# First loop of a Perceiver kernel: keys normalised by GpSimd, three PSUM copies and the first state's weight on ScalarE

## The chip, the cores and the metric

One core of a Trainium2 chip runs the whole program in one launch. The metric is device time in microseconds, lower is better: the median of three runs. The core's engines are named as in the profile: PE (TensorE, matrix products; PEld is its weight load), ACT (ScalarE), DVE (VectorE), POOL (GpSimd) and SP (the queue that starts transfers). Each engine works through its own list of instructions in order; semaphores hold an instruction back until another engine has done something.

## The reference

Two layers over `x` (128 sequences, 32 tokens, 256 wide), with a context of 257 rows for each sequence. The first loop, in which the change lies, computes the first layer's cross-attention and state-space block, and from the same context the keys of the second layer's linear attention:

```python
x = x + _L0_xattn_ref(ctx_1024, _layernorm(x), L0_xattn_wq, L0_xattn_wk, L0_xattn_wv)
x = x + _L0_attn_ref(_layernorm(x), ...)      # selective scan, 512 channels, 16 states
...
# selective scan, every token:
h = h * jnp.exp(A * d_t[..., None]) + (x_t * d_t)[..., None] * B_mat
y_t = h @ c0                                  # c0 = C_mat[0]
# second layer, keys of the linear attention:
x = jax.nn.relu(x) + EPS; x = x / scale
x_norm = jnp.linalg.norm(x, axis=-1, keepdims=True)
xp = x ** 3
return xp / jnp.linalg.norm(xp, axis=-1, keepdims=True) * x_norm
```

So each key row is cubed and multiplied by the quotient of two norms, and the 16 states of a channel, each a scan over the tokens, are summed with a weight per channel and state.

## The kernel before, in words

`main1` is the first loop. A step G takes a group of four sequences (128 token rows) through attention and keys (stage A, group G), finishes the keys of the group before (stage C) and, four steps later, takes one block of 128 channels of four groups through the scan (stage J, and stage Z for what is left of it one step on). Steps 5 to 31 have all four stages. Every fourth step, step G with G % 4 = 0, and the one behind it also hold an output projection on PE (`pe_out`), and the step with G % 4 = 3 the next queries. The order on each engine is written out by hand in `pe_step`, `act_step`, `pool_step` and `dve_step`; nothing reorders it.

Keys: PE multiplies (`pe_keys`), DVE takes the product out of PSUM into a ring of six tiles (`kcube`, L1056), ACT squares it and sums the squares (L783), POOL makes the cube (L921), ACT squares and sums the cube (L790). For each pair of sequences POOL then makes the quotient of norms (`pool_ratio`, L911 and L915, into `rk`), and ACT multiplies the cubes by it in place (`act_normalise`, L801, four instructions of 128x256). PE uses them in `pe_gram` and `pe_key_sums`.

Scan: for each of eight pairs q of states ACT makes the decays (`act_decay`, L761, two `abuf` tiles in turn) and DVE scans (`dve_scan`, L1024). Pairs 1 to 5 are weighed by ACT (`act_weigh`, L770) and added by POOL (`pool_add`, L928 for pair 1 and L931 for the others); pair 4's and 5's sums, and the last sum `pool_join` (L936), come one step later. DVE then adds POOL's sum to its own (L1142) and goes on, in this order, with the scan of the next block's pair 0:

```python
dve.wait_ge(S["pacc_done"], NSUM * (Z + 1))
dve.tensor_tensor(yg[:, Z % CB, :], yg[:, Z % CB, :], yac[:, 0, :], ALU.add).then_inc(S["y_summed"], 1)
```

The first state of pair 0 is weighed by PE: a product with a diagonal matrix (`pe_states`, L640) into PSUM, one step after its scan. Three more results leave PSUM by copies of DVE: the turned probabilities `pT` (L1106), the turned attention output `oT` (L1149) and the key sums `kse` (L1193).

Of the kernel before, what the change touches and what calls it, by code (L numbers as in the profile page):

```python
# [34 lines left out]
BY_PE = tuple(q for q in range(NPAIR) if q not in BY_POOL and q not in BY_DVE)  # L35
NPE = len(BY_PE)
# [88 lines left out]
def big_home(v, k):  # L125
# [11 lines left out]
    ("rinv_ready", NG), ("y_state", NACC * NG), ("scan_done", NST * NG), ("decay_ready", NST * NG), ("y_full", NPE * NG))  # L137
# [3 lines left out]
def loop1_tiles(sb):  # L141

    m_qk = sb("m_qk", [P, DC, D])
    wv = sb("wv", [P, DC, D])
    w_k = sb("w_k", [P, DC, D])
    wv1 = sb("wv1", [P, DC, D])
    kbias = sb("kbias", [P, 2, D], BF16)
    ones_b = sb("ones_b", [P, P], BF16)
    epi = sb("epi", [P, D])
    left_n = [sb(f"left_n{i}", [P, D]) for i in range(2)]  # L150
    pairmask = sb("pairmask", [P, 2])
    kcube = [sb(f"kcube{i}", [P, 2, D]) for i in range(RING)]
# [31 lines left out]
    diag = sb("diag", [P, CB, P])  # L184
# [31 lines left out]
def prologue1(nc, a, v, sem):  # L216
    (ident, isp, nhalf, roots, ones, kv_all, ks_all, m_qk, wv, w_k, wv1, w_pT, w_oT, kbias, ones_b, epi, bout, cols, a_neg,
     w_st, d_vec, b_x, b_gh, db_x, left_n, pairmask, diag, abuf, gL, gP, yg, qT, delta, dx) = (v[k] for k in (
        "ident isp nhalf roots ones kv_all ks_all m_qk wv w_k wv1 w_pT w_oT kbias ones_b epi bout cols a_neg "
        "w_st d_vec b_x b_gh db_x left_n pairmask diag abuf gL gP yg qT delta dx").split())  # L220
# [16 lines left out]
    v["in_mask"], v["in_w"], v["s_left"], v["s_diag"] = in_mask, in_w, s_left, sem("pro_diag")  # L237
# [211 lines left out]
def main1(nc, a, v, prep):  # L449
    (ident, ones, nhalf, roots, kv_all, ks_all, cx, cT, m_qk, wv, w_k, wv1, w_pT, w_oT, kbias, ones_b, epi, bout, a_neg, w_st, d_vec,  # L450
     b_x, b_dl, b_gh, db_x, left_n, pairmask, diag, kcube, ksq, junk, s26, rat, rk, Gs, kvt, kse, xcur, xT, qT, bst, mv0, mv1,
# [3 lines left out]
            "b_x b_dl b_gh db_x left_n pairmask diag kcube ksq junk s26 rat rk Gs kvt kse xcur xT qT bst mv0 mv1 "  # L455
# [103 lines left out]
    def pe_scores(pe, G):  # L559
        pe.wait_ge(S["cT_in"][G % 2], 16 * (G // 2 + 1))  # L560
        if G % SG == 0:
            pe.wait_ge(S["pj_act"], act_took("q", 2 * (G // SG) + 1))
        if G >= 2:
            pe.wait_ge(S["kse_ready"], G - 1)
        if G:
            pe.wait_ge(S["p_ready"], G)
        for dc in range(DC):
            for b in range(GB):
                t0 = (G % SG * GB + b) * T
                last = pe.matmul(ps_s[b * T:(b + 1) * T, 0:L], qT[:, dc, t0:t0 + T], cT[G % 2][:, b, dc, :],  # L570
                                 start=(dc == 0), stop=(dc == DC - 1), skip_group_check=True)
        last.then_inc(S["s_full"], 1)
# [59 lines left out]

    def pe_states(pe, J, q):
        k = BY_PE.index(q)
        if k == 0 and J == 0:
            pe.wait_ge(v["s_diag"], CB)
        pe.wait_ge(S["scan_done"], NST * J + 2 * q + 1)
        if J:
            pe.wait_ge(S["y_read"], J)
        pe.matmul(ps_y[:, :], diag[:, J % CB, :], pe_home(J, q)[:, 0, :], start=True, stop=True).then_inc(S["y_full"], 1)  # L640
# [23 lines left out]
    def pe_step(pe, G):  # L664
# [19 lines left out]
        A, C, J, Z, g, sc = at(G - 1)  # L684
        if J is not None:
            pe_states(pe, J, 0)
        A, C, J, Z, g, sc = at(G)
# [60 lines left out]
    def pe_home(J, q):  # L748
        return gL[0]

# [42 lines left out]
    def act_normalise(act, G, pair):  # L793
        k = 2 * G + pair
        act.wait_ge(S["rk_ready"], k + 1)
        act.wait_ge(S["s6_ready"], 2 * (k + 1))
        for i in range(2):
            N = G * GB + 2 * pair + i
            t = kcube[N % RING]
            for j in range(2):  # L800
                last = act.activation(t[:, j, :], t[:, j, :], ACT.Copy, scale=rk[k % 2][:, 2 * i + j:2 * i + j + 1])  # L801
            last.then_inc(S["kn_ready"], 1)

    def act_gram(act, G, b):
# [4 lines left out]
        act.activation(Gs[:, :, b, :], b3(ps_g, DC), ACT.Copy).then_inc(S["gs_ready"], 1)  # L809

# [6 lines left out]
    def act_step(act, G):  # L817
# [31 lines left out]
        if C is not None:  # L849
            act_gram(act, C, 1)  # L850
            act_normalise(act, C, 1)
# [64 lines left out]

    def pool_cube(pool, G, b):
# [20 lines left out]
    def pool_step(pool, G):  # L938
# [58 lines left out]
    def dve_scan(dve, J, q):  # L997
# [67 lines left out]
    def dve_step(dve, G):  # L1065
# [120 lines left out]
        if C is not None:  # L1186
# [15 lines left out]

    def dve_diagonals(dve):
        n = 2 * BY_PE[0]
        for cb in range(CB):
            dve.tensor_scalar(diag[:, cb, :], ident[:, :], w_st[:, cb, n:n + 1], None, ALU.mult).then_inc(v["s_diag"], 1)

    with nc.Block() as block:
# [43 lines left out]
        def _(dve):  # L1252
            dve_stats0(dve, 0)
            dve.wait_ge(v["in_mask"], 32)
            for G in range(-1, STEPS + 1):
# [7 lines left out]
                if G == 2:  # L1263
                    dve_diagonals(dve)
# [934 lines left out]
```

## Time and profile before

| | |
|---|---|
| three runs | 1789.62 us median, 1785.12 to 1793.94 |
| span of the profiled execution | 1792.2 us (its time beside the span is not given) |
| first loop | about the first 1100 us |
| 400 to 700 us: busy PE, DVE, ACT, POOL | 291.79, 286.43, 287.39, 214.25 us of 300 |
| granted TensorE clock there | 1.00 of full speed |

The profile is one execution on the chip. Its page gives busy time by engine; the timeline lists instructions by start time, in microseconds from the span's start, with the idle time before them in brackets and what ended it; groups of instructions give a count, the busy time and the mean of one in nanoseconds. Busy PE is modelled, since matrix products overlap.

### The profile page before, as it was taken

What the parts mean: (1) busy time and instruction counts of PE and PEld (TensorE: products, weight loads), DVE (VectorE), ACT (ScalarE), POOL (GpSimd) and SP (SyncE); (2) the same over time, 40 slices, a digit from 0 to 9 for tenths busy, and PEclk for the clock granted to TensorE, in tenths of its full rate; (3) what the DMA queues carried; (4) which work ended last, traced back from release to release, by engine and by line L of the source; (5) the groups of instructions that cost most, each with busy time, mean ns of one, the idle gap of its engine ahead of it and who ended that gap; (6) DMA issues with size and microseconds to landing.
All of it is one profiled execution on the core that took longest, in us unless ns stands there. A gap on an engine that the chain in (4) does not pass through costs nothing. (4 is left out here: it accounts for less than half of the span.)

```text
span 1792.2 us, 41870 instructions
## 1 busy us (share of the span) xinstructions
PE 1626.6 (91%) x13936; PEld 1117.8 (62%) x13967; DVE 1510.3 (84%) x2798; ACT 1498.2 (84%) x3471; POOL 1204.1 (67%) x1430
## 2 busy tenths in 40 slices
PE   7999999999999999999999853779999999999974
PEld 4666566565665666566565521557777777777752
DVE  5439999999999999999999999556888888888853
ACT  4569999999999999999999968136888888888864
POOL 2537767677676776767767654177888888878752
PEclk9999999999999999999999966898999999999976
DMA  9413122122231321223122130000000000000000
GB/s 261 133 63 118 54 85 99 54 101 83 72 111 54 107 77 60 100 77 107 54 68 81 48 117 0 15 12 8 17 18 12 17 15 15 15 15 15 12 7 13
DMA packets 54227, 107.11 MB, mean 60 GB/s; under 512 B 8401, under 2 KB 30929, under 8 KB 49233
## 3 DMA queue, kind: packets, MB, share of 16 engines
q1 hardware_dynamic: 54096, 105.51, 18.0%
q8 instruction: 66, 1.08, 0.2%
q14 instruction: 65, 0.52, 0.1%
HBM read 96.97 MB, written 8.52 MB: 59 GB/s over the span
## 5 line engine op out<-in xcount | busy, mean ns | idle before, releaser
L761 ACT ACTIVATE abuf<-delta,cols 128x496 f32<-128x496 f32 x512 | 331.2, 705 | 4.1 <-DVE yac L1024 3.0
L931 POOL TENSOR_TENSOR yac<-yac,gP 128x1024 f32<-128x1024 f32 x128 | 302.8, 2365 | 33.3 <-ACT gP L770 31.7
L1024 DVE TENSOR_TENSOR_SCAN gP<-abuf,ps_s 128x512 f32<-128x512 f32 x256 | 296.3, 1201 | 0.4 <-POOL yac L931 0.4
L582 PE MATMUL ps_kv<-w_k,cT 128*128 128x256 f32 x1024 | 255.4, 392 | 0.0
L594 PE MATMUL ps_kv<-kcube,cx 128*128 128x256 f32 x1024 | 249.3, 386 | 0.6 <-ACT kcube L801 0.5
L651 PE MATMUL ps_kv<-hT,w_pT 128*128 128x512 f32 x384 | 190.9, 621 | 45.3 <-ACT delta L846 35.9
L921 POOL TENSOR_TENSOR kcube<-kcube,ksq 128x512 f32<-128x512 f32 x128 | 166.1, 1298 | 93.7 <-ACT ksq L783 93.7
L594 PEld LDWEIGHTS ps_kv<-kcube,cx 128*128 128x128 f32 x1024 | 190.5, 191 | 58.9 <-issue 28.7
L582 PEld LDWEIGHTS ps_kv<-w_k,cT 128*128 128x128 f32 x1024 | 184.1, 190 | 49.1 <-issue 29.2
L770 ACT ACTIVATE gP<-gP,cols 128x512 f32<-128x512 f32 x256 | 170.2, 717 | 0.0
L911 POOL TENSOR_TENSOR rat<-s,roots 128x8 f32<-128x8 f32 x64 | 105.9, 1655 | 93.8 <-ACT junk L790 93.8
L1024 DVE TENSOR_TENSOR_SCAN gL<-abuf,ps_s 128x512 f32<-128x512 f32 x128 | 148.7, 1203 | 1.7 <-ACT abuf L761 1.6
L651 PEld LDWEIGHTS ps_kv<-hT,w_pT 128*128 128x128 f32 x384 | 70.4, 196 | 113.9 <-issue 49.8
L1599 PE MATMUL ps_t<-pjT,gT 128*128 128x256 f32 x512 | 119.5, 387 | 0.0
L801 ACT ACTIVATE kcube<-kcube,rk 128x256 f32<-128x256 f32 x256 | 109.2, 508 | 4.1 <-POOL rk L915 4.1
L1599 PEld LDWEIGHTS ps_t<-pjT,gT 128*128 128x128 f32 x512 | 95.7, 191 | 24.2 <-issue 11.9
L783 ACT ACTIVATE ksq<-kcube 128x256 f32<-128x256 f32 x256 | 103.5, 409 | 8.2 <-DVE kcube L1056 8.2
L790 ACT ACTIVATE junk<-kcube 128x256 bf16<-128x256 f32 x256 | 103.9, 411 | 4.6 <-POOL kcube L921 4.6
L1056 DVE TENSOR_TENSOR kcube<-ps_kv,epi 128x512 f32<-128x512 f32 x128 | 87.2, 681 | 24.1 <-PE ps_kv L582 24.1
L809 ACT ACTIVATE Gs<-ps_kv 128x512 f32<-128x512 f32 x128 | 75.3, 588 | 22.4 <-PE ps_kv L594 22.4
L1939 DVE TENSOR_TENSOR kTm<-kTe,mask 128x1024 f32<-128x1024 f32 x32 | 50.4, 1574 | 29.8 <-ACT kTe L1769 29.8
L1024 DVE TENSOR_TENSOR_SCAN gV<-abuf,ps_s 128x512 f32<-128x512 f32 x64 | 74.4, 1204 | 0.3
(327 smaller groups left out, 4056.0 us busy)
## 6 DMA issues: line engine op xcount, KB each, us to landing
cT<-in_h_ctxT SPq DMA_DIRECT2D x32, 1028.0 KB, 7.4
cx<-in_ctx SPq DMA_DIRECT2D x32, 1024.0 KB, 5.4
xT<-in_h_xT SPq DMA_DIRECT2D x8, 512.0 KB, 3.7
xcur<-in_x SPq DMA_DIRECT2D x32, 128.0 KB, 2.1
left_n<-in_ctx SPq DMA_DIRECT2D x128, 32.0 KB, 1.9
x_mid<-xb SPq DMA_DIRECT2D x16, 256.0 KB, 2.4
x_c<-x_mid SPq DMA_DIRECT2D x32, 128.0 KB, 2.0
out<-y SPq DMA_DIRECT2D x32, 128.0 KB, 1.7
```

The lines of the kernel that those rows point to most:

```text
L582: last = pe.matmul(bank[:, j * D:(j + 1) * D], cT[G % 2][:, b, dc, j * P:(j + 1) * P], w_k[:, dc, :], start=False, stop=(dc == DC - 1), sk ...
L594: last = pe.matmul(ps_g[:, dc * D:(dc + 1) * D], cx[G % 2][:, b, j, dc * P:(dc + 1) * P], kcube[N % RING][:, j, :], start=(j == 0), stop=( ...
L651: last = pe.matmul(ps_p, w_pT[:, dc, r * P:(r + 1) * P], hT[s % 2][:, dc, :], start=(dc == 0), stop=(dc == DC - 1))
L761: act.activation(abuf[q % 2][:, i, :].rearrange("p (b t) -> p b t", t=T)[:, :, 1:T], delta[J % 2][:, :].rearrange("p (b t) -> p b t", t=T) ...
L770: last = act.activation(t[:, i, :], t[:, i, :], ACT.Copy, scale=w_st[:, J % CB, 2 * q + i:2 * q + i + 1])
L790: last = act.activation(junk[:, j, :], kcube[N % RING][:, j, :], ACT.Square, accum_out=s26[p][:, 4 + 2 * k + j:5 + 2 * k + j])
L801: last = act.activation(t[:, j, :], t[:, j, :], ACT.Copy, scale=rk[k % 2][:, 2 * i + j:2 * i + j + 1])
L911: pool.tensor_tensor(rat[p][:, :], s26[p][:, :], roots[:, :], ALU.pow).then_inc(S["rat_ready"], 1)
L921: pool.tensor_tensor(t[:, :, :], t[:, :, :], ksq[:, :, :], ALU.mult).then_inc(S["k3_ready"], 1)
L931: pool.tensor_tensor(yac[:, :, :], yac[:, :, :], pool_home(q)[:, :, :], ALU.add).then_inc(S["pacc_done"], 1)
L1024: dve.tensor_tensor_scan(dst[:, i, :], abuf[q % 2][:, i, :], ps_u[:, :], 0.0, ALU.mult, ALU.add).then_inc(S["scan_done"], 1)
L1599: last = pe.matmul(ps_c1[:, 0:D], gT[:, f, :], W["pjT"][:, f, :], start=(f == 0), stop=(f == FC - 1))
```

## The change

POOL takes over the normalisation (`pool_normalise`, behind each `pool_ratio`); ACT takes over the copies of `pT`, `oT` and `kse` and the first state's weight, which it writes into the PSUM tile `ps_y`; the diagonal tiles and PE's product with them go. Two waits of PE are added because the readers of a PSUM bank have changed engine.

```diff
@@ pe_scores
         if G >= 2:
             pe.wait_ge(S["kse_ready"], G - 1)
+            pe.wait_ge(S["kvt_ready"], G - 1)
@@ pe_finish
         pe.wait_ge(S["gs_ready"], GB * (G + 1))
+        pe.wait_ge(S["kse_ready"], G + 1)
@@
-    def pe_states(pe, J, q):
...
-        pe.matmul(ps_y[:, :], diag[:, J % CB, :], pe_home(J, q)[:, 0, :], start=True, stop=True).then_inc(S["y_full"], 1)
+    def act_first_state(act, J):
+        n = 2 * FIRST
+        act.wait_ge(S["scan_done"], NST * J + n + 1)
+        if J:
+            act.wait_ge(S["y_read"], J)
+        act.activation(ps_y[:, :], gL[0][:, 0, :], ACT.Copy, scale=w_st[:, J % CB, n:n + 1]).then_inc(S["y_full"], 1)
@@
-    def act_normalise(act, G, pair):
...
-                last = act.activation(t[:, j, :], t[:, j, :], ACT.Copy, scale=rk[k % 2][:, 2 * i + j:2 * i + j + 1])
-            last.then_inc(S["kn_ready"], 1)
+    def act_probabilities(act, A):
+        act.wait_ge(S["pT_full"], A + 1)
...
+        act.activation(pT[:, :], ps_m[:, 0:2 * P], ACT.Copy).then_inc(S["pT_ready"], 1)
+    def act_attended(act, A):
+        act.wait_ge(S["oT_full"], A + 1)
...
+        act.activation(oT[:, :, :], b3(ps_m[:, 0:D], DC), ACT.Copy).then_inc(S["oT_ready"], 1)
+    def act_key_sums(act, C):
+        act.wait_ge(S["kse_full"], C + 1)
...
+        act.activation(kse[:, :], ps_f[:, D:2 * D], ACT.Copy).then_inc(S["kse_ready"], 1)
@@
+    def pool_normalise(pool, G, pair):
+        k = 2 * G + pair
+        pool.wait_ge(S["rk_ready"], k + 1)
+        pool.wait_ge(S["s6_ready"], 2 * (k + 1))
+        for i in range(2):
+            N = G * GB + 2 * pair + i
+            t = kcube[N % RING]
+            for j in range(2):
+                last = pool.tensor_scalar(t[:, j, :], t[:, j, :], rk[k % 2][:, 2 * i + j:2 * i + j + 1], 1.0, ALU.mult, ALU.mult)
+            last.then_inc(S["kn_ready"], 1)
@@ pool_step
             pool_ratio(pool, C, 1)
+            pool_normalise(pool, C, 1)
...
             pool_ratio(pool, A, 0)
+            pool_normalise(pool, A, 0)
@@ dve_step
-            dve.tensor_copy(pT[:, :], ps_m[:, 0:2 * P]).then_inc(S["pT_ready"], 1)
...
-            dve.tensor_copy(oT[:, :, :], b3(ps_m[:, 0:D], DC)).then_inc(S["oT_ready"], 1)
...
-            dve.tensor_copy(kse[:, :], ps_f[:, D:2 * D]).then_inc(S["kse_ready"], 1)
```

POOL, one step of the loop in the program before, from the sum of pair 4 (`gP2`) to the second cube of the group (`kcube5`):

```order
L931 TENSOR_TENSOR yac<-yac,gP2 128x1024
L911 TENSOR_TENSOR rat1<-s26_1,roots 128x8
L915 TENSOR_TENSOR rk1<-rat1 128x4
L921 TENSOR_TENSOR kcube4<-kcube4,ksq 128x512
L931 TENSOR_TENSOR yac<-yac,gP0 128x1024
L936 TENSOR_TENSOR yac<-yac 128x512
L921 TENSOR_TENSOR kcube5<-kcube5,ksq 128x512
```

And in the changed program:

```order
L945 TENSOR_TENSOR yac<-yac,gP2 128x1024
L914 TENSOR_TENSOR rat1<-s26_1,roots 128x8
L918 TENSOR_TENSOR rk1<-rat1 128x4
L928 TENSOR_SCALAR kcube2<-kcube2,rk1 128x256 x2
L928 TENSOR_SCALAR kcube3<-kcube3,rk1 128x256 x2
L935 TENSOR_TENSOR kcube4<-kcube4,ksq 128x512
L945 TENSOR_TENSOR yac<-yac,gP0 128x1024
L950 TENSOR_TENSOR yac<-yac 128x512
L935 TENSOR_TENSOR kcube5<-kcube5,ksq 128x512
```

Four normalising instructions stand between the quotient and the cube, the sum of pair 5 (`gP0`) and the joining sum. The other pair's four stand in the same way behind its quotient, ahead of the sum of pair 1.

ACT, the place of the first normalisation, before (`gP` is pair 5's weighing, `junk` the squares of the cube, `dx` the scan's direct term):

```order
L770 ACTIVATE gP<-gP,cols 128x512 x2
L809 ACTIVATE Gs<-ps_kv 128x2x256
L801 ACTIVATE kcube<-kcube,rk 128x256 x4
L790 ACTIVATE junk,s_0<-kcube 128x256 x2
L859 ACTIVATE dx<-ps_kv,db_x,cols 128x512
```

And in the changed program:

```order
L762 ACTIVATE gP<-gP,cols 128x512 x2
L790 ACTIVATE Gs<-ps_kv 128x2x256
L796 ACTIVATE pT<-ps_m 128x256
L782 ACTIVATE junk,s_0<-kcube 128x256 x2
L859 ACTIVATE dx<-ps_kv,db_x,cols 128x512
```

The copy of `pT` stands where the four multiplications stood. ACT further on in the same step, changed program:

```order
L802 ACTIVATE oT<-ps_m 128x256
L875 ACTIVATE gate<-ps_kv,cols 128x512
L782 ACTIVATE junk,s_0<-kcube 128x256 x2
L745 ACTIVATE abuf<-delta,cols 128x16x31 x2
L755 ACTIVATE ps_t<-gL,cols 128x512
L762 ACTIVATE yac<-yac,cols 128x512 x2
L790 ACTIVATE Gs<-ps_kv 128x2x256
L808 ACTIVATE kse<-ps_c 128x256
```

Of these `oT`, `ps_t` (the first state) and `kse` are new, and four multiplications that stood where `kse` stands are gone.

## Rows read from the trace of the kernel before

**Rows 1.** Page: the span; busy us (share of it) and instructions by engine
```profile
span 1792.2 us, 41870 instructions
...
PE 1626.6 (91%) x13936; PEld 1117.8 (62%) x13967; DVE 1510.3 (84%) x2798; ACT 1498.2 (84%) x3471; POOL 1204.1 (67%) x1430
```
**Rows 2.** Timeline of ACT (start us, us, instruction), pair 4's weighing in five steps
```profile
497.73 1.33 ACT L770 ACTIVATE gP<-gP,cols 128x512 f32<-128x512 f32 x2
...
530.23 1.32 ACT L770 ACTIVATE gP<-gP,cols 128x512 f32<-128x512 f32 x2
...
563.41 1.32 ACT L770 ACTIVATE gP<-gP,cols 128x512 f32<-128x512 f32 x2
...
594.40 1.33 ACT L770 ACTIVATE gP<-gP,cols 128x512 f32<-128x512 f32 x2
...
626.25 1.32 ACT L770 ACTIVATE gP<-gP,cols 128x512 f32<-128x512 f32 x2
```
**Rows 3.** Timeline of ACT inside the third of these steps
```profile
570.52 1.70 ACT L801 ACTIVATE kcube<-kcube,rk 128x256 f32<-128x256 f32 x4
...
573.57 0.78 ACT L859 ACTIVATE dx<-ps_kv,db_x,cols 128x512 f32<-128x512 f32 x1 [0.55 <-issue]
...
591.60 0.41 ACT L790 ACTIVATE junk<-kcube 128x256 bf16<-128x256 f32 x1
```
**Rows 4.** Timeline of DVE in the same step
```profile
574.42 0.69 DVE L1142 TENSOR_TENSOR yg<-yg,yac 128x512 f32<-128x512 f32 x1
...
577.32 0.40 DVE L1149 COPY oT<-ps_m 128x256 f32<-128x256 f32 x1
577.63 0.68 DVE L1153 SCALAR_TENSOR_TENSOR yg<-gate,yg 128x512 f32<-128x512 f32 x1
...
586.63 0.15 DVE L1177 TENSOR_SCALAR ve<-mv 128x1 f32<-128x1 f32 x1
```
**Rows 5.** Timeline of PE, and of DVE, around the second output projection
```profile
528.32 3.62 PE L661 MATMUL ps_kv<-w_oT,yg 128*128 128x256 f32 x16
...
531.97 0.69 DVE L1063 TENSOR_TENSOR xb<-xb,ps_kv 128x512 f32<-128x512 f32 x1 [1.03 <-PE ps_kv L661]
```
**Rows 6.** Timeline of POOL in the third step
```profile
564.81 2.36 POOL L931 TENSOR_TENSOR yac<-yac,gP 128x1024 f32<-128x1024 f32 x1
...
568.92 0.20 POOL L915 TENSOR_TENSOR rk<-rat 128x4 f32<-128x4 f32 x1
569.08 1.28 POOL L921 TENSOR_TENSOR kcube<-kcube,ksq 128x512 f32<-128x512 f32 x1
...
572.76 1.27 POOL L936 TENSOR_TENSOR yac<-yac 128x512 f32<-128x512 f32 x1
576.41 1.27 POOL L921 TENSOR_TENSOR kcube<-kcube,ksq 128x512 f32<-128x512 f32 x1 [2.38 <-ACT ksq L783]
...
586.86 0.23 POOL L964 TENSOR_TENSOR nbias<-mv,nhalf 128x1 f32<-128x1 f32 x1 [1.80 <-DVE ve L1177]
...
590.15 1.26 POOL L921 TENSOR_TENSOR kcube<-kcube,ksq 128x512 f32<-128x512 f32 x1
```
**Rows 7.** Groups (count, busy us, mean ns), ACT and PE, 400 to 1000 us
```profile
L824 ACT ACTIVATE hT<-ps_m 128x256 f32<-128x256 f32 x19 | 7.0, 369 | 3.2 <-PE ps_m L682 3.2
...
L640 PE MATMUL ps_t<-gL,diag 128*128 128x512 f32 x38 | 19.5, 594 | 0.0
```
**Rows 8.** Groups of POOL over the whole span: 128x256 with two inputs and with one
```profile
L958 POOL TENSOR_TENSOR xb<-xcur,bout 128x256 f32<-128x256 f32 x32 | 23.5, 734 | 0.0
...
L1836 POOL COPY x4b<-x 128x256 f32<-128x256 f32 x32 | 12.7, 398 | 3.5 <-issue 3.5
```
**Rows 9.** Line L1136 (ns min/median/max), and timeline of POOL and DVE at one instance
```profile
L1136 DVE SCALAR_TENSOR_TENSOR kv_all<-kvt,pairmask,kv_all x32: 343/347/1130, 75.4 to 1046.4; 128x128 f32<-128x128 f32 x32
...
507.10 1.27 POOL L936 TENSOR_TENSOR yac<-yac 128x512 f32<-128x512 f32 x1
...
507.89 0.64 DVE L1136 SCALAR_TENSOR_TENSOR kv_all<-kvt,pairmask,kv_all 128x128 f32<-128x128 f32 x1
```

More of the change, by code:

```diff
@@ L34 @@
 BY_DVE = (6, 7)
-BY_PE = tuple(q for q in range(NPAIR) if q not in BY_POOL and q not in BY_DVE)
-NPE = len(BY_PE)
+FIRST = 0
 NADD = len(BY_POOL)
@@ L136 @@
         "k_full kf_ready s2_ready k3_ready s6_ready kn_ready g_full gs_ready").split()) + (("x_bst", 2 * NG), ("x_rstd", 2 * NG), ("mx_ready", 2 * NG),
-    ("rinv_ready", NG), ("y_state", NACC * NG), ("scan_done", NST * NG), ("decay_ready", NST * NG), ("y_full", NPE * NG))
+    ("rinv_ready", NG), ("y_state", NACC * NG), ("scan_done", NST * NG), ("decay_ready", NST * NG), ("y_full", NG))
 def loop1_tiles(sb):
@@ L183, in loop1_tiles @@
     db_x = sb("db_x", [P, CB])
-    diag = sb("diag", [P, CB, P])
     xb = [sb(f"xb{i}", [P, SG, D]) for i in range(2)]
@@ L217, in prologue1 @@
     (ident, isp, nhalf, roots, ones, kv_all, ks_all, m_qk, wv, w_k, wv1, w_pT, w_oT, kbias, ones_b, epi, bout, cols, a_neg,
-     w_st, d_vec, b_x, b_gh, db_x, left_n, pairmask, diag, abuf, gL, gP, yg, qT, delta, dx) = (v[k] for k in (
+     w_st, d_vec, b_x, b_gh, db_x, left_n, pairmask, abuf, gL, gP, yg, qT, delta, dx) = (v[k] for k in (
         "ident isp nhalf roots ones kv_all ks_all m_qk wv w_k wv1 w_pT w_oT kbias ones_b epi bout cols a_neg "
-        "w_st d_vec b_x b_gh db_x left_n pairmask diag abuf gL gP yg qT delta dx").split())
+        "w_st d_vec b_x b_gh db_x left_n pairmask abuf gL gP yg qT delta dx").split())
     ps_t, ps_c2, ps_s, ps_m, vleft = v["ps_t"], v["ps_c2"], v["ps_s"], v["ps_m"], v["vleft_dram"]
@@ L236, in prologue1 @@
     s_set, s_act, s_dve, s_own, s_pe, s_pool, s_left = (sem(f"pro_{n}") for n in "set act dve own pe pool left".split())
-    v["in_mask"], v["in_w"], v["s_left"], v["s_diag"] = in_mask, in_w, s_left, sem("pro_diag")
+    v["in_mask"], v["in_w"], v["s_left"] = in_mask, in_w, s_left
     S, cT, cx, xT, xcur = (v[k] for k in "sems cT cx xT xcur".split())
@@ L450, in main1 @@
     (ident, ones, nhalf, roots, kv_all, ks_all, cx, cT, m_qk, wv, w_k, wv1, w_pT, w_oT, kbias, ones_b, epi, bout, a_neg, w_st, d_vec,
-     b_x, b_dl, b_gh, db_x, left_n, pairmask, diag, kcube, ksq, junk, s26, rat, rk, Gs, kvt, kse, xcur, xT, qT, bst, mv0, mv1,
+     b_x, b_dl, b_gh, db_x, left_n, pairmask, kcube, ksq, junk, s26, rat, rk, Gs, kvt, kse, xcur, xT, qT, bst, mv0, mv1,
      ve0, ve1, rstd0, rstd1, nbias, mx, negm, rsum, rinv, pr, pT, o_sb, oT, lnh, xb, hT, delta, dx, gate, abuf, gL, gV, gP, yac, yg) = (
@@ L454, in main1 @@
             "ident ones nhalf roots kv_all ks_all cx cT m_qk wv w_k wv1 w_pT w_oT kbias ones_b epi bout a_neg w_st d_vec "
-            "b_x b_dl b_gh db_x left_n pairmask diag kcube ksq junk s26 rat rk Gs kvt kse xcur xT qT bst mv0 mv1 "
+            "b_x b_dl b_gh db_x left_n pairmask kcube ksq junk s26 rat rk Gs kvt kse xcur xT qT bst mv0 mv1 "
             "ve0 ve1 rstd0 rstd1 nbias mx negm rsum rinv pr pT o_sb oT lnh xb hT delta dx gate abuf gL gV gP yac yg").split())
@@ L631, in pe_sums @@
         last.then_inc(S["kst_full"], 1)
-    def pe_states(pe, J, q):
[L634 to L639, printed above, removed]
-        pe.matmul(ps_y[:, :], diag[:, J % CB, :], pe_home(J, q)[:, 0, :], start=True, stop=True).then_inc(S["y_full"], 1)
     def pe_project(pe, kind, J):
@@ L683, in pe_step @@
             last.then_inc(S["hT_full"], 1)
[L684 to L687, printed above, removed]
         if C is not None:
@@ L745, in pe_step @@
             pe_sums(pe, C)
-    def pe_home(J, q):
-        return gL[0]
     def pool_home(q):
@@ L791, in act_square @@
             last.then_inc(S["s6_ready"], 1)
-    def act_normalise(act, G, pair):
[L794 to L800, printed above, removed]
-                last = act.activation(t[:, j, :], t[:, j, :], ACT.Copy, scale=rk[k % 2][:, 2 * i + j:2 * i + j + 1])
-            last.then_inc(S["kn_ready"], 1)
     def act_gram(act, G, b):
@@ L809, in act_gram @@
         act.activation(Gs[:, :, b, :], b3(ps_g, DC), ACT.Copy).then_inc(S["gs_ready"], 1)
+    def act_probabilities(act, A):
+        act.wait_ge(S["pT_full"], A + 1)
+        if A:
+            act.wait_ge(S["pv_full"], A)
+        act.activation(pT[:, :], ps_m[:, 0:2 * P], ACT.Copy).then_inc(S["pT_ready"], 1)
+    def act_attended(act, A):
+        act.wait_ge(S["oT_full"], A + 1)
+        if A:
+            act.wait_ge(S["o_full"], A)
+        act.activation(oT[:, :, :], b3(ps_m[:, 0:D], DC), ACT.Copy).then_inc(S["oT_ready"], 1)
+    def act_key_sums(act, C):
+        act.wait_ge(S["kse_full"], C + 1)
+        if C:
+            act.wait_ge(S["kst_full"], C)
+        act.activation(kse[:, :], ps_f[:, D:2 * D], ACT.Copy).then_inc(S["kse_ready"], 1)
     def act_query(act, s, ec):
@@ L850, in act_step @@
             act_gram(act, C, 1)
-            act_normalise(act, C, 1)
+        if A is not None:
+            act_probabilities(act, A)
         if A is not None:
@@ L868, in act_step @@
             act_decay(act, J, 2)
+        if A is not None:
+            act_attended(act, A)
+        if J is not None:
             act.wait_ge(S["pj_full"], filled("gate", J))
@@ L876, in act_step @@
             act_decay(act, J, 3)
+            act_first_state(act, J)
             act_weigh(act, J, 1)
@@ L879, in act_step @@
             act_gram(act, C, 3)
-        if A is not None:
-            act_normalise(act, A, 0)
+            act_key_sums(act, C)
         if g == SG - 1 and sc < NS - 1:
@@ L1004, in dve_scan @@
                 dve.wait_ge(S["y_read"], J)
-        elif q in BY_PE:
-            k = BY_PE.index(q)
-            dst = pe_home(J, q)
+        elif q == FIRST:
+            dst = gL[0]
             if J:
@@ L1026, in dve_weigh_first @@
     def dve_weigh_first(dve, Z):
-        n = 2 * BY_PE[0] + 1
+        n = 2 * FIRST + 1
         dve.wait_ge(S["y_full"], Z + 1)
         dve.wait_ge(S["scan_done"], NST * Z + n + 1)
-        dve.scalar_tensor_tensor(out=ps_y[:, :], in0=pe_home(Z, BY_PE[0])[:, 1, :], scalar=w_st[:, Z % CB, n:n + 1], in1=ps_y[:, :],
+        dve.scalar_tensor_tensor(out=ps_y[:, :], in0=gL[0][:, 1, :], scalar=w_st[:, Z % CB, n:n + 1], in1=ps_y[:, :],
                                  op0=ALU.mult, op1=ALU.add).then_inc(S["y_state"], 1)
@@ L1201, in dve_step @@
             dve_keys(dve, A, 3)
[L1203 to L1206, printed above, removed]
     with nc.Block() as block:
@@ L1262, in _ @@
                     dve.wait_ge(v["s_left"], 16 * (2 + HH))
-                if G == 2:
-                    dve_diagonals(dve)
             prep.thresholds(dve)
```

9 lines of the change are left out of this document (removed).

## The prediction

> **What bounds the kernel now.** I read the page first, for the span and the four engines: all are busy for two thirds of the span or more, and none all the time [rows 1], so the answer lies in how they wait for each other in the first loop. Next the timeline of ACT, for the length of a step: the weighing of pair 4 marks it. Four steps in a row take 32.50, 33.18, 30.99 and 31.85 us, together 128.52 [rows 2]; the pattern repeats every four steps. Then one step without an output projection, the third. The reader is to see that ACT is packed there: its only gap is 0.55 us ahead of `dx` [rows 3]. So is DVE, which reaches the sum with `yac` at 574.42, only 0.39 us after POOL's joining sum ends at 572.76 + 1.27 = 574.03 [rows 4, 6]. In the longer steps PE sets the pace: DVE waits 1.03 us for the output projection [rows 5]. POOL has gaps of 2.38 and 1.80 us in the step [rows 6], but both lie behind the place where the first new work goes.
>
> So three engines are nearly in balance, and POOL, the one with room, has its room elsewhere than where room is needed.
>
> **The change, part by part.** *ACT.* Eight multiplications a step go; four take 1.70 us, so 3.4 us a step [rows 3]. Three copies from PSUM come; the same form, `hT`, takes 0.37 us [rows 7], so at most 1.1. The first state's weighing is one instruction of the kind of which two take 1.32 [rows 2], so 0.66; its output in PSUM is the one thing no row shows, and I keep 0.6 to 0.8. ACT has 1.6 us a step less.
>
> *DVE.* Three copies of 0.40 us go, 577.63 - 577.32 = 0.31 each from start to start, so 0.93 a step [rows 4].
>
> *PE.* The diagonal product goes: 19.5 us in 600 us, in 19 steps, 1.03 us a step [rows 7]. The two added waits are for results that ACT or DVE has ready several microseconds before PE comes to them, so I cost them at nothing; were the cover gone, scores and the products behind them would wait on PE.
>
> *POOL.* Eight multiplications of 128x256 come. Rows bound one: 0.398 us for a copy with one input, 0.734 for a sum with two [rows 8]; below the copy there is no reason to go, since the same data is read and written. The new form reads one tensor and a scalar per partition and multiplies twice. I take 0.50, nearer to the one-input row. The second four follow ratio 2 and lie ahead of pair 1's sum: 2.0 us, where the 1.80 us gap ahead of `nbias` follows [rows 6], so that gap hides nearly all of them. The first four have no gap behind them. They delay the cube, for which ACT waits; pair 5's sum; the joining sum, for which DVE waits; and behind DVE's sum stand all its scans.
>
> So I follow the new path once round, from one weighing of pair 4 to the next, in the third step. (1) Weighing to POOL's sum of pair 4: 564.81 - 563.41 = 1.40 [rows 2, 6]. (2) To the first cube: 569.08 - 564.81 = 4.27 [rows 6]. (3) The multiplications wait for `rk`, which ends at 569.12: with the 0.08 us that the latency from DVE's `ve` (586.78) to `nbias` (586.86) shows [rows 4, 6], and a margin, 0.14 more than the cube did. Then 4 x 0.50 = 2.00. (4) Cube to joining sum: 572.76 - 569.08 = 3.68 [rows 6]. (5) Joining sum and its signal: 1.27 + 0.08 = 1.35. (6) DVE from its sum to the end of `ve`: 586.78 - 574.42 = 12.36, less the `oT` copy, 0.31: 12.05 [rows 4]. DVE is packed there, so this is work. (7) To `nbias` 0.08, from there over pair 2's sum to the third cube 590.15 - 586.86 = 3.29 [rows 6]. (8) That cube, on which ACT's squares wait: 1.26 + 0.04 = 1.30 (before, ACT came to it 0.19 us later than it ended: 591.60 against 591.41 [rows 3, 6]). (9) ACT from those squares to pair 4's weighing: 594.40 - 591.60 = 2.80 [rows 2, 3]. Together 30.36 us without the multiplications, 32.36 with them. Before, this path was shorter than ACT's and DVE's own work; now it is longer. One thing more: DVE's L1136 reads two SBUF tiles, and when it was issued inside a POOL sum it took 0.64 us instead of 0.35 and ended 0.16 us after that sum [rows 9]. It will now fall inside pair 5's sum, and the joining sum follows it; I add 0.1. The step becomes 32.46 us.
>
> In the first two steps PE's output projections still hold: PE needs (by my estimate, with 0.2 us of the diagonal product's gain left behind its wait for ACT's `pT`, and DVE's and ACT's savings of about 0.3 and 0.4 behind it) 64.7 us for the two, against 65.68 [rows 2]; two rounds of the path are 64.92, so the path decides there also. Four steps take 4 x 32.46 = 129.84 instead of 128.52: 0.33 us more a step. Steps 5 to 31 are such steps, 27 of them: +8.9 us. In the steps ahead of them and behind them scan or keys are missing and POOL has room; I cost them at nothing, give or take 3 us. 1792.2 + 8.9 = 1801 on the profiled execution's span [rows 1]; that lies 0.14% over the median of the runs, so 1798.6 there. I say 1799. ACT's 1.6 us turn into its wait for the cube, DVE's 0.9 into its wait for the joining sum.
>
> **The rivals.** *The forecast* (POOL's path decides, 0.52). With 0.40 us for one multiplication the path is 32.06 us, PE holds the first two steps at 64.7, and the four take 128.8: +2 us, 1792. With 0.60 it is 32.86: +20 us, 1809.
>
> *DVE is also blocked at its sum* (0.20). DVE's sum with `yac` reads two SBUF tiles, as L1136 does. POOL's second cube waits for ACT's squares; they now follow the first cube by 0.05 us, two squares of 0.80, and 576.41 - 573.57 = 2.84 from `dx` on [rows 3, 6], 3.7 together; the joining sum ends 3.68 - 1.28 + 1.27, also 3.7, after the first cube does [rows 6]. If the cube starts first, by less than 0.1 us, DVE's sum waits for most of its 1.27 us, some 1.05: 33.5 us a step, +37 us, 1826; if in half the steps, about 1812. For it: L1136's 0.64 and its longest, 1.13 us [rows 9]. Against it: the order is a dead heat, and in the second step DVE comes later. The Trainium skill (SBUF — State Buffer, Who interferes with whom) says that a VectorE instruction with two SBUF inputs and a GpSimd one that reads SBUF exclude each other, the second to issue waiting until the first is done. By that rule this rival's 1826 comes out whenever POOL is first, and the trace agrees at L1136.
>
> *The multiplication costs as much as a sum* (0.12). 4 x 0.234 more: 33.4 us a step, +34 us, 1824. For it: two multiplications for each element. Against it: it reads one tensor.
>
> *The relief comes through* (0.12, the other side). If POOL's four hide in its gaps, the loop shortens by what the least relieved engine gives, DVE's 0.93 us a step: 27 x 0.93 = 25 us, 1765. It decides from the point at which the four end within the 0.39 + 0.31 us that the joining sum has; the copy row's 0.398 for one speaks against it. Half of it, by a path shorter than I read, gives 1777.
>
> *No difference that has one cause* (0.04): about 1790.
>
> **How the numbers follow.** A difference of 0.5%, 9 us, is about what a measurement of this kernel can tell. Faster by more: 0.12, the relief. Slower by more, above 1798.6: the blocked sum 0.20, the dear multiplication 0.12 and the half of the forecast with more than about 0.50 us for one, 0.25: 0.57. Within: 0.31. The range leaves 0.1 on each side: from 1785, between the relief and the forecast's low end, to 1827, just over the two dear cases.
>
> **What would show it.** Right: in the third kind of step, ACT's squares of the cube wait for POOL's cube by 1 to 2.5 us; DVE waits about 2 us for `yac` at its sum; a step of about 32.4 us in all four places; the new multiplication at 0.45 to 0.55 us. Blocked: DVE's sum at more than 1 us instead of 0.69. Wrong: the four steps together below 128 us, or POOL's path with a gap between the multiplications and the joining sum.

## The result: 1.85% slower, by a block between two engines that the forecast had held for the less likely case

The changed kernel takes 1822.36 us (median of four runs, 1818.51 to 1825.25), the kernel before 1789.17 beside it: a ratio of 1.0185, interval 1.0159 to 1.0212. The forecast was 1799 us, +9; the measured difference is +33, inside the range and on the forecast's side, but three and a half times its size. What happened is the rival "DVE is also blocked at its sum", forecast at 1826, in three steps of four.

The page of the changed kernel (span, then busy time by engine; it answers to [rows 1]):

```profile
span 1822.9 us, 41825 instructions
...
PE 1606.3 (88%) x13872; PEld 1107.5 (61%) x13903; DVE 1520.5 (83%) x2698; ACT 1445.1 (79%) x3343; POOL 1321.2 (72%) x1686
```

PE and ACT are relieved (1606.3 and 1445.1 us against 1626.6 and 1498.2) and POOL has 117 us more, as the change says. DVE is the row to stop at: it has 100 instructions less and yet 10 us more of busy time. Work was taken from it, and something makes the rest longer.

Then the length of a step. The start of the probabilities `pr` on ACT marks step 4 and step 31 in both kernels (minimum, median and longest duration in ns, then first and last start in us). Before:

```profile
L831 ACT ACTIVATE pr<-ps_c,negm,rstd x28: 549/557/567, 117.8 to 981.1; 128x257 f32<-128x257 f32 x28
```

And in the changed kernel:

```profile
L830 ACT ACTIVATE pr<-ps_c,negm,rstd x28: 547/554/562, 118.4 to 1006.5; 128x257 f32<-128x257 f32 x28
```

The 27 steps from step 4 to step 31 take 863.3 us before and 888.1 after: +24.8 of the profiled execution's +30.7. Most of the rest, 5.4 us, lies between step 31 and POOL's first `x_p` at the start of the second loop (162.5 us before, 167.9 after). What follows differs by 0.1 us.

Four steps in the changed kernel, by pair 4's weighing on ACT (start, duration; it answers to [rows 2]):

```profile
511.18 1.32 ACT L762 ACTIVATE gP<-gP,cols 128x512 f32<-128x512 f32 x2
...
544.36 1.32 ACT L762 ACTIVATE gP<-gP,cols 128x512 f32<-128x512 f32 x2
...
576.53 1.32 ACT L762 ACTIVATE gP<-gP,cols 128x512 f32<-128x512 f32 x2
...
609.71 1.32 ACT L762 ACTIVATE gP<-gP,cols 128x512 f32<-128x512 f32 x2
...
642.88 1.32 ACT L762 ACTIVATE gP<-gP,cols 128x512 f32<-128x512 f32 x2
```

They are 33.18, 32.17, 33.18 and 33.17 us. The two without an output projection were 30.99 and 31.85 before [rows 2]; they grew by 2.2 and 1.3. The two with one were 65.68 together and are 65.35. From here on a step's length is taken from one start of `pr` to the next, which moves only the boundary inside that pair: by it the four are 33.25, 32.43, 30.99 and 31.85 us before and 33.45, 31.90, 33.18 and 33.17 in the changed kernel.

The POOL timeline of the third of these steps (start, duration, instruction, in brackets idle time before it and what ended it; it answers to [rows 6]):

```profile
582.04 0.20 POOL L918 TENSOR_TENSOR rk<-rat 128x4 f32<-128x4 f32 x1
582.34 1.85 POOL L928 TENSOR_SCALAR kcube<-kcube,rk 128x256 f32<-128x256 f32 x4
584.15 1.28 POOL L935 TENSOR_TENSOR kcube<-kcube,ksq 128x512 f32<-128x512 f32 x1
585.38 2.38 POOL L945 TENSOR_TENSOR yac<-yac,gP 128x1024 f32<-128x1024 f32 x1
587.84 1.28 POOL L950 TENSOR_TENSOR yac<-yac 128x512 f32<-128x512 f32 x1
589.11 1.27 POOL L935 TENSOR_TENSOR kcube<-kcube,ksq 128x512 f32<-128x512 f32 x1
595.63 1.66 POOL L914 TENSOR_TENSOR rat<-s,roots 128x8 f32<-128x8 f32 x1 [5.25 <-ACT junk L782]
```

And the DVE timeline beside it (it answers to [rows 4]):

```profile
586.61 1.29 DVE L1147 SCALAR_TENSOR_TENSOR kv_all<-kvt,pairmask,kv_all 128x128 f32<-128x128 f32 x1
589.22 1.71 DVE L1153 TENSOR_TENSOR yg<-yg,yac 128x512 f32<-128x512 f32 x1 [1.31 <-POOL yac L950]
590.85 2.32 DVE L1039 TENSOR_TENSOR_SCAN gL<-abuf,ps_s 128x512 f32<-128x512 f32 x2
```

Here is the whole result. POOL is busy without a gap from the quotient to the second cube. DVE waits 1.31 us for the joining sum, and with the 0.94 us by which `kv_all` was blocked under pair 5's sum (1.29 instead of 0.35) that is about the 2 us of the forecast; then its own sum takes 1.71 us where it took 0.69 [rows 4], because POOL's second cube had started 0.11 us ahead of it (589.11 against 589.22). The sum ends 0.55 us after the cube does (589.22 + 1.71 = 590.93 against 590.38), about its own length: it did its work after the cube, not beside it. Behind it stand the scans, and ACT, which needs them, waits:

```profile
585.46 0.42 ACT L782 ACTIVATE junk<-kcube 128x256 bf16<-128x256 f32 x1 [1.46 <-POOL kcube L935]
...
592.09 0.71 ACT L745 ACTIVATE abuf<-delta,cols 128x496 f32<-128x496 f32 x1 [1.38 <-DVE gL L1039]
...
606.89 0.42 ACT L782 ACTIVATE junk<-kcube 128x256 bf16<-128x256 f32 x1 [0.94 <-POOL kcube L935]
```

These are ACT's three waits of over half a microsecond in the step: two for POOL's cubes, where the forecast put them, and one for DVE's scan, which is the block's mark. How often it happens is one row of the line's durations:

```profile
L1153 DVE TENSOR_TENSOR yg<-yg,yac x32: 683/1706/1722, 160.5 to 1153.8; 128x512 f32<-128x512 f32 x32
```

21 of the 32 sums take over 1.3 us. Of the eleven that escape, the last five have no cube beside them, as the keys are done by then; the other six are those of the second step with a projection, as the rival's "against" had it. POOL there:

```profile
555.67 1.29 POOL L950 TENSOR_TENSOR yac<-yac 128x512 f32<-128x512 f32 x1
558.64 1.27 POOL L935 TENSOR_TENSOR kcube<-kcube,ksq 128x512 f32<-128x512 f32 x1 [1.68 <-ACT ksq L775]
```

DVE is late behind the projection, ACT's `dx` waits for it and comes late, and with it the squares and the cube, which starts 1.58 us after the sum (557.06).

### The profile page after: what moved, and what is told of

Read it like the earlier page. It is cut to its first block and busy times, and to the rows that moved or that the text cites. A ratio compares the mean times of both kernels' runs of the same rounds, so it can differ in the third digit from the quotient of the medians.

```text
span 1822.9 us, 41825 instructions
## 1 busy us (share of the span) xinstructions
PE 1606.3 (88%) x13872; PEld 1107.5 (61%) x13903; DVE 1520.5 (83%) x2698; ACT 1445.1 (79%) x3343; POOL 1321.2 (72%) x1686
## 5 line engine op out<-in xcount | busy, mean ns | idle before, releaser
L745 ACT ACTIVATE abuf<-delta,cols 128x496 f32<-128x496 f32 x512 | 334.9, 702 | 42.7 <-DVE gL L1039 39.5
L928 POOL TENSOR_SCALAR kcube<-kcube,rk 128x256 f32<-128x256 f32 x256 | 118.3, 482 | 6.3
L1814 POOL TENSOR_TENSOR kTm<-kTe,mask 128x1024 f32<-128x1024 f32 x32 | 64.3, 2008 | 15.1 <-ACT kTe L1765 15.1
```

The costliest lines, as they stand in the source:

```text
L928: last = pool.tensor_scalar(t[:, j, :], t[:, j, :], rk[k % 2][:, 2 * i + j:2 * i + j + 1], 1.0, ALU.mult, ALU.mult)
```

## Experiments

Two theories stood after this. **Theory 1**: the rise has two parts, POOL's longer path (about 0.3 us a step, the forecast) and the block of DVE's sum by POOL's second cube (about 1 us in three of four steps). **Theory 2**: the sum is long for another reason, and POOL's path alone, dearer than I priced it, makes the step. All ratios below are to the kernel before, on the same chip.

### cube_waits: the second cube waits until DVE's sum is done

The changed kernel, with one wait more on POOL. The cube is merely late, nothing is left out.

```diff
+            if Z is not None:
+                pool.wait_ge(S["y_summed"], Z + 1)
             pool_cube(pool, A, 1)
```

> The changed kernel, but GpSimd's second cube of a group waits until VectorE has done its sum with yac, so the two never overlap. Theory 1 (most of the loss is VectorE's sum being shut out by the cube that starts with it, 1.71 us instead of 0.69): the sum goes back to about 0.7 us, three of four steps shorten from 33.2 to about 32.2 us, the run to about 1802 us, ratio 1.005 to 1.010. Theory 2 (the longer chain through the multiplications alone costs it, the overlap is hidden): no change, ratio 1.018 or a little more, since a wait is added.

Measured: 1805.56 us, 1.0085 (1.0061 to 1.0110). POOL's two rows and DVE's row at the place, in the third kind of step:

```profile
578.35 1.28 POOL L950 TENSOR_TENSOR yac<-yac 128x512 f32<-128x512 f32 x1
580.50 1.27 POOL L935 TENSOR_TENSOR kcube<-kcube,ksq 128x512 f32<-128x512 f32 x1 [0.87 <-DVE yg L1155]
```

```profile
579.73 0.69 DVE L1155 TENSOR_TENSOR yg<-yg,yac 128x512 f32<-128x512 f32 x1 [1.31 <-POOL yac L950]
```

The sum starts the same 0.10 us after the joining sum ends (578.35 + 1.28 = 579.63) and takes 0.69 us again. Steps: 33.24, 31.85, 32.16, 32.15 us. From step 4 to step 31 the loop takes 872.1 us, 8.8 more than before and 16.0 less than the changed kernel. An idle POOL made the kernel faster. So the block is worth some 16 us here, and what is left is the size that I had forecast for POOL's path, +8.9. Theory 2 is out.

### sum_from_psum: DVE's sum with one input in SBUF instead of two

A wait could help for another reason. Here the cube may overlap the sum freely, but the last weighing leaves its result in PSUM, so that the sum reads one tile of SBUF only.

```diff
-            dve.scalar_tensor_tensor(out=yg[:, Z % CB, :], in0=gV[k][:, i, :], scalar=w, in1=ps_y[:, :],
+            dve.scalar_tensor_tensor(out=ps_y[:, :], in0=gV[k][:, i, :], scalar=w, in1=ps_y[:, :],
...
-            dve.tensor_tensor(yg[:, Z % CB, :], yg[:, Z % CB, :], yac[:, 0, :], ALU.add).then_inc(S["y_summed"], 1)
+            dve.tensor_tensor(yg[:, Z % CB, :], ps_y[:, :], yac[:, 0, :], ALU.add).then_inc(S["y_summed"], 1)
```

> The changed kernel, but VectorE's last weighing stays in PSUM and the sum reads PSUM and yac, so that it has one SBUF input instead of two; order and times of issue stay. Theory 1, with two SBUF inputs as the cause: the sum takes about 0.75 us although the cube still starts with it, the step is about 32.2 us, ratio 1.005 to 1.010. Rival (anything that overlaps a GpSimd cube is slowed): the sum still takes 1.7 us, ratio 1.018.

Measured: 1805.61 us, 1.0093 (1.0069 to 1.0118). DVE and POOL at the place:

```profile
579.33 0.69 DVE L1153 TENSOR_TENSOR yg<-ps_t,yac 128x512 f32<-128x512 f32 x1 [1.29 <-issue]
```

```profile
577.97 1.27 POOL L950 TENSOR_TENSOR yac<-yac 128x512 f32<-128x512 f32 x1
579.24 1.27 POOL L935 TENSOR_TENSOR kcube<-kcube,ksq 128x512 f32<-128x512 f32 x1
```

(ACT's first state, which writes the same PSUM tile, now waits for the sum.) The cube starts 0.09 us ahead of the sum, as in the changed kernel, runs right over it, and the sum takes 0.69 us. Two inputs in SBUF are what makes it wait. The Trainium skill (SBUF — State Buffer, Who interferes with whom) says that a VectorE instruction with two SBUF inputs and a GpSimd instruction that reads SBUF exclude each other, and that one with a single SBUF input, outside the two-port modes, does not; the trace agrees in both halves: 1.71 us with two, 0.69 with one, under the same cube.

### normalise_alone: before, with only the normalisation on POOL

> The kernel before with one part of the change: the normalisation on GpSimd; copies and first state stay on VectorE and TensorE. Theory 1 (GpSimd's chain and the shut-out sum decide): VectorE keeps its oT copy in the chain, 0.3 us, so a step of about 33.5 us, ratio 1.018 to 1.025. Theory 3 (the copies and the first state on ScalarE cost the time): ratio about 1.00 or below, as ScalarE has 3.4 us less a step.

The edit is the two calls of `pool_normalise` in place of ACT's; the copies stay on DVE, the diagonal product on PE. Measured: 1809.16 us, 1.0115 (1.0087 to 1.0142), below what theory 1 had and above what theory 3 had: both missed. For theory 1 the reason is the same race, lost by the other side. POOL and DVE:

```profile
582.69 1.28 POOL L933 TENSOR_TENSOR yac<-yac 128x512 f32<-128x512 f32 x1
584.13 1.76 POOL L918 TENSOR_TENSOR kcube<-kcube,ksq 128x512 f32<-128x512 f32 x1 [0.16 <-ACT ksq L783]
```

```profile
584.08 0.69 DVE L1141 TENSOR_TENSOR yg<-yg,yac 128x512 f32<-128x512 f32 x1 [1.31 <-POOL yac L933]
```

ACT's squares end later relative to the joining sum, so the cube waits 0.16 us for them; the sum starts 0.05 us ahead of the cube and takes 0.69, and now it is the cube that is long, 1.76 us instead of 1.28. A long cube costs the step little: the third step takes 32.46 us. The line's durations show the tie:

```profile
L1141 DVE TENSOR_TENSOR yg<-yg,yac x32: 678/692/1709, 158.2 to 1143.6; 128x512 f32<-128x512 f32 x32
```

Two of the 32 sums take 1.71 us all the same, and their two steps take 33.48 and 33.49 us where the other steps of the third kind take 32.45 to 32.49: the block's price once more, inside one kernel. Which engine is shut out is decided in the third step by 0.05 us one way, in the changed kernel by 0.11 the other. What tips it can be read from the two traces, though no run isolates it: with the `pT` copy still on DVE, the product `ps_s` ends there at 581.20, and ACT's `dx` starts at 581.28, 0.25 us after the start of the record ahead of it (581.03); in the changed kernel DVE's product ends at 585.66, well ahead, and `dx` follows the record ahead of it by 0.09 us (586.18, 586.27). The 0.16 us between the two is what the cube lacks. Read so, relieving DVE of a copy made ACT's squares, and so the cube, early enough to shut DVE out.

### rest_alone: the change without the normalisation on POOL

> The changed kernel with both normalisations back on ScalarE, so the other parts of the change alone. Theory 1: GpSimd's chain is as before, no shut-out; ScalarE has about 1.4 us a step more than before, so steps of about 32 us in the light places, VectorE and TensorE each 0.9 less: ratio 0.995 to 1.008. Theory 3: the loss stays, ratio 1.015 or more.

The changed kernel with both normalisations back on ACT. Measured: 1818.44 us, 1.0155 (1.0123 to 1.0186): a miss of theory 1, by which I had expected about no change; it is what theory 3 said here, though theory 3 failed in normalise_alone. ACT then has the three copies and the first state on top of all it had. Busy us of the engines (PE, PEld, DVE, ACT, POOL) from 400 to 700 us:

```profile
400.00:700.00 300.00, 281.05 (x1708) 183.33 (x1708) 276.98 (x398) 289.91 (x738) 205.69 (x172) 0.99 0.25 83
```

DVE falls from 286.43 us to 276.98 and ACT is the fullest. PE's and DVE's longest waits from 400 to 1000 us (sum, times, longest):

```profile
PE ps_m L673 <- ACT lnh L917: 17.0, 10, 1.7
PE ps_m L685 <- ACT pr L841: 8.6, 9, 1.0
PE ps_kv L642 <- ACT hT L834: 7.5, 4, 1.9
```

```profile
DVE kvt L1209 <- PE ps_c L607: 13.9, 9, 2.7
DVE gL L1052 <- ACT abuf L745: 8.1, 13, 0.6
```

PE waits for ACT, and DVE for both (its wait for `ps_c` was 9.3 us before). Alone, each half of the change costs: 1.15% and 1.55%. Together they cost 1.85%, less than the sum. That fits the one half's relieving ACT, which the other loads, but no run isolates it.

### first_state_alone: only the first state's weight moves to ACT

> The kernel before with one part of the change: the first state weighed by ScalarE, no diagonal product. Theory A (the first state on ScalarE costs what ScalarE and the last steps, which have scans alone, cannot hide): the light step, packed on ScalarE but for 0.55 us, grows from 30.9 to 31.0 to 31.6 us, the steps with output projections shorten by up to 0.9, and the last steps, 4 us longer together in all kernels run so far that have it, stay so: ratio 1.000 to 1.008. Theory B (the last steps are longer for another part of the change): the last steps as before, ratio 0.992 to 1.000.

Before, with the diagonal product replaced by ACT's weighing. Measured: 1796.24 us, 1.0033 (1.0011 to 1.0054): the ratio as theory A had it, its parts not, as the light step did not grow and the steps with projections did not shorten. The instruction takes 0.68 us (mean of 19 in the changed kernel from 400 to 1000 us; the forecast had 0.66), and PE's 1.03 us a step [rows 7] bring nothing: the steps are 33.28, 32.93, 30.91 and 31.91 us, the 27 steps 867.3 against 863.3. The one that clearly grew is the second with a projection, by half a microsecond, a little less than ACT was given.

### second_pair_on_act: the four multiplications without a gap go back to ACT

The changed kernel, with the normalisation that stands ahead of the cube and the joining sum back on ACT; the other four multiplications, those with POOL's 1.8 us gap behind them, stay on POOL.

```diff
+        if C is not None:
+            act_normalise(act, C, 1)
...
             pool_ratio(pool, C, 1)
-            pool_normalise(pool, C, 1)
```

> The changed kernel, but the multiplications that stand ahead of the cube, the sum of pair 5 and the joining sum go back to ScalarE; the other pair's stay on GpSimd. Theory 1 (GpSimd's chain is made long by the first four alone): VectorE no longer waits for the joining sum, the light step is bound by ScalarE's own work, about 30.4 us, no shut-out; ratio 0.988 to 1.000. Rival (eight multiplications on GpSimd are too many wherever they stand, or ScalarE's new work costs as in the rest alone): ratio 1.008 or more.

Measured: 1785.00 us, 0.9979 (0.9968 to 0.9990). Steps: 33.25, 31.80, 30.38, 31.64 us. In the third, DVE has no idle time of over 0.10 us, and these rows say what its step is made of:

```profile
566.74 0.69 DVE L1159 SCALAR_TENSOR_TENSOR kv_all<-kvt,pairmask,kv_all 128x128 f32<-128x128 f32 x1
567.39 0.69 DVE L1165 TENSOR_TENSOR yg<-yg,yac 128x512 f32<-128x512 f32 x1
...
570.24 0.84 DVE L1171 SCALAR_TENSOR_TENSOR yg<-gate,yg 128x512 f32<-128x512 f32 x1
571.01 2.32 DVE L1051 TENSOR_TENSOR_SCAN yac<-abuf,ps_s 128x512 f32<-128x512 f32 x2
```

The copies took 0.93 us off DVE. `kv_all` now falls inside POOL's joining sum (566.01 to 567.29) and takes 0.65 us from start to start, where it took 0.26 (574.16 to 574.42 before), and `yg<-gate,yg`, which starts inside the second cube (569.26 to 570.54), 0.77 instead of 0.60 (577.63 to 578.23 before). So 0.56 of the 0.93 is given back to these two, 0.37 stays; the step was 30.8 to 31.0 before and is 30.38. The 27 steps take 854.0 us, 9.3 less than before; of that the time shows some 3.

### second_pair_state_on_pe: and the first state back on PE

> second_pair_on_act with the first state's weight put back on PE (diagonal product, as before): what is left of the change is the second four multiplications on GpSimd, and the three PSUM copies on ScalarE. Theory (the gain of second_pair_on_act comes from DVE's 0.93 us a step, and the state's move to ScalarE is worth something only where PE sets the step): the light step stays 30.3 to 30.7 us, the sum stays 0.69, the step behind the first projection goes back from 31.8 to 32.2 to 32.5; ratio 0.997 to 1.003, at or above second_pair_on_act's 0.9979. Rival (ScalarE sets the light step there; it is relieved of 0.66 us): the light step falls below 30.2 and the ratio is below 0.996.

Measured: 1774.37 us, 0.9915 (0.9891 to 0.9938): the fastest kernel of the study, 0.8% faster than before, and both theories missed. The steps are 33.24, 31.78, 30.38 and 31.64 us, the same as in second_pair_on_act to 0.02: neither does PE's product cost the step behind the projection anything, nor does ACT's relief shorten the light one.

```profile
L847 ACT ACTIVATE pr<-ps_c,negm,rstd x28: 547/558/565, 114.3 to 968.4; 128x257 f32<-128x257 f32 x28
```

968.4 - 114.3 = 854.1 us for the 27 steps, against 863.3 before: 9.2 of the 14.9 us by which its profiled execution is shorter. Ahead of step 4 it is 3.5 us shorter, from step 31 to the second loop 2.7. Against second_pair_on_act the traces differ by 5.8 us, none of it in the 27 steps: 1.4 ahead of them, 2.1 behind them, 2.4 in the second loop, whose code is the same and which took between 644.3 and 651.6 us in all these profiles. The timed difference between the two is 10.6 us. The profiled execution here is the slowest of the four, 4.7 us above their median (1779.09 against 1774.37), so the rest of the difference lies in executions that left no trace, and its cause stays open.

### first_pair_on_pool: before, with only those other four multiplications on POOL

> The kernel before with only the four multiplications behind the other quotient (those ahead of pair 1's sum) moved from ScalarE to GpSimd; nothing else changes. Theory (GpSimd's gap of 1.8 us there hides them, DVE sets the light step): steps within 0.2 us of before (33.2, 32.4, 30.9, 31.9), ratio 0.996 to 1.003, and ScalarE's 1.7 us turn into waits. Rival (ScalarE sets the light step, which its one gap of 0.55 us before would say): the light step falls by 0.3 us or more, ratio 0.990 to 0.996. Rival (the gap is too small): nbias and what follows come later, the light step grows by 0.2 us or more, ratio above 1.004.

Measured: 1788.48 us, 0.9999 (0.9986 to 1.0013). POOL's wait at the place, and ACT's new one (400 to 1000 us):

```profile
POOL nbias L974 <- DVE ve L1187: 10.0, 18, 0.7
```

```profile
ACT junk L790 <- POOL kcube L930: 15.7, 10, 1.6
```

The wait for `ve` was 36.9 us in 18 places and is 10.0: the gap hid the 1.85 us, as the forecast said. ACT is 1.7 us a step lighter and the steps are unchanged (33.25, 32.42, 30.79, 31.98), so ACT, for all its full rows [rows 3], did not set them. For the light one second_pair_on_act shows that DVE did: there DVE's copies are gone while ACT has gained about as much as it lost, and the step falls to 30.38. ACT relieved further in second_pair_state_on_pe leaves it there.

### scan_first and scan_first_psum: DVE's sum behind its next scan

The changed kernel with the scan of pair 0 ahead of the sum, so that the sum no longer holds the scans; the second run also takes the sum's input from PSUM, as above.

```diff
+        if J is not None:
+            dve_scan(dve, J, 0)
         if Z is not None:
...
-        if J is not None:
-            dve_scan(dve, J, 0)
```

> The changed kernel with VectorE's scan of pair 0 ahead of its sum with yac, so that the scan runs while GpSimd still adds. Theory 1: the chain through the joining sum is shorter by the scan, 2.25 us; VectorE is then bound by its own work of some 30 us and by two shut-out instructions of about 1 us each, if they still fall into GpSimd's sums: a light step of 31 to 32 us, ratio 0.995 to 1.005. Rival (GpSimd's chain through the cube and ScalarE decides, not the one through the joining sum): 33 us, ratio 1.015 or more.

> As the one with the scan first, and with the sum reading PSUM and yac, so that a GpSimd cube cannot shut it out. Theory 1: about 1 us a step less than with the scan first alone wherever the sum was shut out there, a light step of 30.5 to 31 us, ratio 0.985 to 0.998. Rival (the shut-out cost is hidden once the scan stands first): the same as with the scan first alone.

Measured: 1799.61 us, 1.0047 (1.0033 to 1.0062), and 1794.02, 1.0031 (1.0019 to 1.0043). DVE in scan_first:

```profile
578.41 0.85 DVE L1155 TENSOR_TENSOR yg<-yg,yac 128x512 f32<-128x512 f32 x1
```

DVE doesn't wait for the joining sum any more, the sum is 0.85 us, and the third step is 31.06 us instead of 33.18, 30.89 with PSUM. The order of two instructions on DVE takes most of the loss out: the 27 steps are back at 864.4 and 861.6 us against 863.3 before. The second run missed, as I had expected it to beat the kernel before: its 27 steps do by 1.7 us, its time does not; from step 31 to `x_p` its trace has 166.5 us against 162.5, and from there on 651.5 against 648.5.

## Why the forecast was wrong

- **POOL's price: nearly right.** One multiplication takes 0.46 us (1.85 for four; the page's mean of 256 is 482 ns); I took 0.50. It lies nearer to the copy's row than to the sum's [rows 8], as argued. "The multiplication costs as much as a sum" is out by this row alone.
- **POOL's path once round: right.** 30.36 us and four multiplications are 32.2; cube_waits, in which nothing is blocked at the sum, has 32.16 and 32.15, and each piece of the path is there within 0.1 us of the sum's. The 0.1 us added for L1136 isn't needed: it took 1.29 us there, but inside DVE's wait for the joining sum.
- **The steps with a projection: the mechanism wrong, the size right by luck.** I held that the path decides there too, 64.92 us for the two, and put PE at 64.7. They are 65.09 us in cube_waits (33.24 and 31.85), but also 65.04 in second_pair_on_act, where POOL's path is shorter; the first is 33.23 to 33.30 in most of the variants. In cube_waits PE has no idle time of over 0.15 us from 503.58 to 557.06, all of the first step and most of the second. So it is PE that holds them and not POOL's path, and my estimate for PE was about 0.4 us low.
- **The added waits of PE: not quite free.** PE's scores wait for `kvt` five times in 600 us of the changed kernel, 0.6 us at most. I had said several microseconds of cover. The step in which projections stand is 33.24 with such waits in cube_waits and 33.25 without them, so they cost nothing that can be seen.
- **The step that failed: which of two equal times to take as the likely one.** I worked out that ACT's squares free the second cube 3.7 us after the first one and that the joining sum ends 3.7 us after it, called that a dead heat, and gave the forecast to the side on which nothing happens. The block's price was right, 1.05 us forecast and 1.71 - 0.69 = 1.02 measured, and so was its cause. But a tie isn't even. After the joining sum POOL goes on with its own next instruction at once (587.84 + 1.28 = 589.12, cube at 589.11); DVE first has to hear of it, which takes 0.10 us (589.22). The 0.08 us for such a signal stood in my own sum at step (5). With both at 3.7 the cube goes first. The rival deserved more than the forecast. That its 1826 lies so near 1822.36 is in part luck: it had the block in all four steps and nothing behind step 31, and the 27 steps gave 24.8 us of its 37.
- **What lies behind step 31: missed.** I put it at nothing, give or take 3 us. It is +5.4, and the block is at most 1 us of that: only one long sum lies there, 1.72 us, in step 31. Up to the last of the 32 sums the changed kernel is 5.5 us longer than before (147.2 against 141.7 from step 31's `pr`), cube_waits 4.7, normalise_alone 3.1 and first_state_alone 2.9, so it comes with both of these parts of the change; which wait makes it no run isolates. From that sum to `x_p` the same code takes 20.8 us before and 20.7 in the changed kernel, but 17.8 in cube_waits and in first_pair_on_pool, which is why cube_waits shows only +1.7 for the whole stretch.

Together: the path's +8.8 us in 27 steps, 16.0 by the block there, 5.4 behind them and 0.5 around that make the profiled +30.7.

## What to carry to other kernels

Where work is moved onto GpSimd, list the VectorE instructions with two SBUF inputs that come to stand beside a GpSimd instruction, above all one that waits for GpSimd itself and whose successor on GpSimd is free to run: the engine that has just signalled is ahead by the time that the signal takes, 0.10 us here. One operand in PSUM or one wait took the block out here (each 16 us of the 27 steps), and with the next scan put ahead the sum took 0.85 us instead of 1.71 (24 us). And look for the part of the work behind which the trace shows a gap: moving that half alone cost nothing (0.9999), and with DVE's copies moved as well the kernel got faster (0.9915).

## What the runs showed of the hardware that was not expected

- **The loser changes with hundredths of a microsecond.** 0.11 us one way makes the sum 1.71 us long, 0.05 us the other way makes the cube 1.76; the first costs a step 1 us, the second hardly anything.
- **Records of ACT grow while it has no gap, its pace does not.** In rest_alone the same squares are recorded at 0.52 us after some 80 us without idle time (from 551) and at 0.40 after a gap of 0.41 us (ahead of 647.67):

```profile
631.48 0.52 ACT L775 ACTIVATE ksq<-kcube 128x256 f32<-128x256 f32 x1
631.88 0.52 ACT L775 ACTIVATE ksq<-kcube 128x256 f32<-128x256 f32 x1
...
649.55 0.40 ACT L775 ACTIVATE ksq<-kcube 128x256 f32<-128x256 f32 x1
649.94 0.40 ACT L775 ACTIVATE ksq<-kcube 128x256 f32<-128x256 f32 x1
```

From start to start both pairs take 0.40 us. Weighings of 128x512 grow in the same stretch from 722 ns at 560 us to 841 at 643, with 0.61 us between starts. Here the spacing of the starts is the cost, not the recorded duration.
